# Causal mask in an attention and mixture-of-depths kernel: from TensorE matmuls on the scores to GpSimd selects on the exponentials

## The diff under test

The four mask matmuls of a diagonal double step are gone, with the mask matrix, and every pair of score matmuls now releases its own exponential. A new item ("MK", d) stands in the plan right ahead of ("PV", d) if d is on the diagonal. In it GpSimd waits for each of the two exponentials and sets, in place in attb, the elements of the 128x128 diagonal block (of both heads) whose key is behind the query to zero, by an affine select. The products of a diagonal double step wait for these selects, by a count MASKS, instead of for the exponentials.

```diff
+def on_diagonal(d):
+    return DS[d][3] >= 2 * DS[d][1]
+
+MASKS = {}
+for _d in range(ND):
+    MASKS[_d] = MASKS.get(_d - 1, 0) + 2 * on_diagonal(_d)
...
                 plan += slot
+                if on_diagonal(d):
+                    plan.append(("MK", d))
                 plan.append(("PV", d))
...
-                            start=True, stop=not dg, tile_position=(hh * 64, 0))
-                    if not diag:
-                        mm.then_inc(sem["t_sc"], 1)
-                if diag:
-                    for s, kt, n0, dg in geometry(d):
-                        for hh in range(2):
-                            mm = e.matmul(out=PS[s % 2][:, hh * 512 + n0:hh * 512 + n0 + 128],
-                                          lhsT=maskT, rhs=ident_b, start=False, stop=True)
-                        mm.then_inc(sem["t_sc"], 1)
+                            start=True, stop=True, tile_position=(hh * 64, 0))
+                    mm.then_inc(sem["t_sc"], 1)

             def products(d):
                 r, qc, hp, m = DS[d]
                 g = group(r, qc, hp)
-                e.wait_ge(sem["a_ex"], 2 * d + 2)
+                if on_diagonal(d):
+                    e.wait_ge(sem["g_mk"], MASKS[d])
+                else:
+                    e.wait_ge(sem["a_ex"], 2 * d + 2)
...
             for it in PLAN:
                 kind = it[0]
-                if kind == "LL":
+                if kind == "MK":
+                    for s, kt, n0, dg in geometry(it[1]):
+                        e.wait_ge(sem["a_ex"], s + 1)
+                        a = attb[s % 4].rearrange("p (h q) -> p h q", h=2)[:, :, n0:n0 + 128]
+                        e.affine_select(out=a, in_=a, pattern=[[0, 2], [1, 128]], base=0, channel_multiplier=-1,
+                                        compare_op=ALU.is_ge, fill=0.0).then_inc(sem["g_mk"], 1)
+                elif kind == "LL":
```

More of the change, by code:

```diff
@@ L25 @@
 NHP = H // 2
-NEG = -30000.0
 NXB = 4
@@ L436 @@
 v_c v_cc v_pc v_rp v_ov v_hp v_bs v_ag v_mr v_x2 v_sc v_h2 v_s2 v_rk v_rr v_rq v_rp2 v_ri v_wc v_wd v_ca v_z v_fc v_nc v_b v_td v_ya v_yb
-g_io g_ln g_rs g_lg g_gn
+g_io g_ln g_rs g_lg g_gn g_mk
 d_c d_k0 d_k1 d_v0 d_v1 d_q0 d_q1 d_w0 d_w1 d_w2 d_w3 d_w4 d_w5 d_w6 d_w7
@@ L481, in build_program @@
         ident_b = sb("ident_b", [128, 128], BF16)
-        maskT = sb("maskT", [128, 128], BF16)
         ltm = sb("ltm", [128, 128], BF16)
@@ L607, in scores @@
                     e.wait_ge(sem[f"d_q{g % 2}"], 16 * (g // 2 + 1))
-                diag = geometry(d)[0][3]
                 for s, kt, n0, dg in geometry(d):
@@ L782, in vector @@
                             scalar2=None, op0=ALU.is_equal).then_inc(sem["v_c"], 1)
-            e.tensor_scalar(out=maskT, in0=iota, scalar1=iotac, scalar2=NEG,
-                            op0=ALU.is_gt, op1=ALU.mult)
             e.tensor_scalar(out=ltm, in0=iota, scalar1=iotac, scalar2=None, op0=ALU.is_lt)
```

## The program it belongs to

```python
# x: (32, 2048, 1024) f32; 16 heads of 64
def attn(x, w_qkv, w_proj):
    q, k, v = split_heads(x @ w_qkv)
    att = einsum('bhqd,bhkd->bhqk', q, k) / sqrt(64)
    att = where(tril(ones((t, t))), att, -inf)
    att = softmax(att, axis=-1)
    return einsum('bhqk,bhkd->bhqd', att, v) @ w_proj      # heads merged

def ffn(h, w_router, W1, b1, W2, b2):                      # top half of the tokens
    top_scores, top_idx = top_k(h @ w_router, 1024)
    sel = h[top_idx]
    upd = sigmoid(top_scores) * (gelu(sel @ W1 + b1) @ W2 + b2)
    return h.at[top_idx].add(upd)

x = x + layernorm(attn(layernorm(x)))
x = x + layernorm(ffn(layernorm(x)))
```

## The kernel as it stood

| | |
|---|---|
| time, median of 3 (lowest, highest) | 3375.36 us (3345.8, 3605.16) |
| profiled execution: own time, span | 3365.85 us, 3364.0 us |
| span of the 8 cores in it | 3325.6 to 3364.0 us |
| mean granted TensorE clock of the cores | 0.922 to 0.927 |
| busy, slowest core: PE / ACT / DVE / POOL | 2761.8 (82%) / 1651.8 (49%) / 1364.0 (41%) / 886.2 us (26%) |
| chain that ended last | PE 57%, DVE 12%, DMA 11%, issue 10%, ACT 5%, POOL 3% |
| mask matmuls (PE, line 623) | 1024 of 219 ns median in the records, 2% of the chain |
| exponentials (ACT, line 1131) | 1280, 1187.2 us, mean 983 ns |

### Its profile

One profiled execution on the slowest core, in us unless ns is written; L12 is line 12 of the kernel. 1 busy time (PEld: TensorE's weight loads), 2 busy tenths in 40 slices (PEclk: granted clock), 3 DMA queues, 4 the chain that ended last, 5 costly groups with the idle time before them and its releaser, 6 DMA issues.

```text
span 3364.0 us, 66112 instructions; the slowest of 8 cores (3325.6 to 3364.0 us)
## 1 busy us (share of the span) xinstructions
PE 2761.8 (82%) x22023; PEld 1391.0 (41%) x22023; DVE 1364.0 (41%) x2720; ACT 1651.8 (49%) x1930; POOL 886.2 (26%) x1447
## 2 busy tenths in 40 slices
PE   4978888776799899976789899987669997776995
PEld 2434444433344444433344444543334444433442
DVE  4454554457512413456622422445741312463222
ACT  3335777634445557733445556753344657721230
POOL 1323433233301311332311321233331112223211
PEclk9989999988899899988899999998789999688998
DMA  6768987543545655554455665656345554534663
GB/s 225 205 196 250 295 258 246 178 151 128 172 138 179 198 181 170 194 190 161 140 168 178 193 205 161 216 172 208 123 146 170 181 170 145 170 123 142 196 179 127
DMA packets 270339, 607.34 MB, mean 181 GB/s; under 512 B 31512, under 2 KB 89984, under 8 KB 269632
## 3 DMA queue, kind: packets, MB, share of 16 engines
q1 hardware_dynamic: 188368, 326.98, 33.3%
q0 software_dynamic: 81648, 276.13, 24.1%
HBM read 429.94 MB, written 173.05 MB: 179 GB/s over the span
## 4 chain that ended last, share of the span: by engine, by line
PE 57%; DVE 12%; DMA 11%; issue 10%; ACT 5%; POOL 3%; another core or an unknown queue 1%; DVEq 1%; SPq 0%; ACTq 0%; POOLq 0%
PE OV L739 13%; PE OV L751 12%; PE OV L702 8%; PE PS L613 6%; PE OV L718 6%; PE PV L638 5%; PE OV L687 4%; DVE st L773 4%; ACT attb L1131 3%; DMA xin<-x 3%; DMA gt<-h_d,idr 2%; PE PS L623 2%; DVE g_sel L820 1%; DMA stage<-w_qkv 1%; DMA qt<-q_d 1%
## 5 line engine op out<-in xcount | busy, mean ns | idle before, releaser
L1131 ACT ACTIVATE attb<-PS,cpool 128x1024 bf16<-128x1024 f32 (+3 forms) x1280 | 1187.2, 983 | 792.3 <-PE PS L623 417.1
L751 PE MATMUL OV<-zg,stage 128*128 128x512 bf16 x2048 | 473.0, 382 | 32.9 <-DVE g_ut L893 21.8
L613 PE MATMUL PS<-qt,stage 64*128 64x512 bf16 (+3 forms) x2560 | 394.3, 368 | 127.1 <-ACT attb L1131 112.5
L739 PE MATMUL OV<-g_sel,stage 128*128 128x512 bf16 x2048 | 447.7, 380 | 16.1 <-ACT zg L1177 13.2
L638 PEld LDWEIGHTS PV<-stage,attb 128*128 128x128 bf16 x8704 | 362.6, 101 | 224.2 <-issue 120.8
L638 PE MATMUL PV<-stage,attb 128*128 128x65 bf16 x8704 | 392.2, 198 | 76.4 <-DVE aot L837 75.1
L702 PE MATMUL OV<-h1T,stage 128*128 128x512 bf16 x1152 | 298.2, 407 | 56.9 <-DVE ao L848 21.1
L1195 POOL TENSOR_SCALAR lcol<-st 128x1 f32<-128x1 f32 x160 | 45.9, 287 | 1113.2 <-DVE st L776 1110.2
L1177 ACT ACTIVATE zg<-OV,b1c 128x512 bf16<-128x512 f32 x256 | 175.5, 687 | 323.4 <-PE OV L739 323.3
L751 PEld LDWEIGHTS OV<-zg,stage 128*128 128x128 bf16 x2048 | 191.7, 98 | 288.7 <-issue 83.5
L739 PEld LDWEIGHTS OV<-g_sel,stage 128*128 128x128 bf16 x2048 | 198.8, 98 | 260.3 <-issue 25.6
(11 more groups left out here) (156 smaller groups left out, 2859.6 us busy)
## 6 DMA issues: line engine op xcount, KB each, us to landing
stage<-w_t SPq DMA_DIRECT2D x512, 256.0 KB
stage<-wqk_t SPq DMA_DIRECT2D x144, 256.0 KB
xin<-x POOLq DMA_DIRECT2D x60, 512.0 KB
xr<-x POOLq DMA_DIRECT2D x60, 512.0 KB
x_d<-xr POOLq DMA_DIRECT2D x60, 512.0 KB, 4.0
y<-pf POOLq DMA_DIRECT2D x60, 512.0 KB
v_d<-vst POOLq DMA_DIRECT2D x32, 528.0 KB
stage<-v_d SPq DMA_DIRECT2D x32, 528.0 KB
```

Source lines behind the costliest of these rows:

```text
L613: mm = e.matmul(out=PS[s % 2][:, hh * 512 + n0:(hh + 1) * 512], lhsT=kt_[g % 2][hh * 64:hh * 64 + 64, kt * 128:(kt + 1) * 128], rhs=qt[g % ...
L739: mm = e.matmul(out=ov, lhsT=wt[:, ci * 128:(ci + 1) * 128], rhs=selT[:, ci * 512:(ci + 1) * 512], start=(ci == 0), stop=(ci == NC - 1))
L751: mm = e.matmul(out=ov, lhsT=wt[:, f8 * 128:(f8 + 1) * 128], rhs=zg[:, ft * 512:(ft + 1) * 512], start=(ft == 0), stop=(ft == NF - 1))
L1131: e.activation(out=attb[s % 4].rearrange("p (h q) -> p h q", h=2)[:, :, n0:512], in_=PS[s % 2].rearrange("p (h q) -> p h q", h=2)[:, :, n0 ...
```

## Expected

TensorE was taken to bound the attention stretch, ScalarE's exponentials close behind. Stalls of 493 us, against 102 us of masks and 150 us absorbed, gave about +240 us on 3365: 3600 us predicted, between 3430 and 3800.

## On the chip

The edit cost 17.6% of the run time.

The changed kernel took 3944 to 3963 us, 1.176 times the kernel before (95% interval 1.162 to 1.190): about 590 us slower. The forecast was 3600 us, at most 3800. The direction was right and the size was not.

A forecast was written before the change was run, and what follows sets the result against it.

The forecast's parts named there:

- mechanism and direction: Diagonal attention steps: products wait for GpSimd's in-order queue, masks behind everything the slot gave it; 0.82 chance of slower.
- the 0.45 us estimated: Two selects per diagonal step on GpSimd: 0.45 us each for a read and a write, estimated from a 0.30 us memset.
- the size of the stalls: Products of the 256 diagonal steps waiting for GpSimd: costs of 493 us in total.
- The sum: Costs in diagonal steps: 335 us, 105 us and 53 us, 493 us together, against 102 us of masks and 150 us absorbed.
- the price of the side items: Diagonal steps with statistics or stores of other kinds ahead on GpSimd: 70 steps at 1.5 us, 105 us.
- the price of a store: Diagonal steps whose slot ends in a K or Q unit: copy, store and two selects stall products about 3.1 us.
- what the mask matmuls were worth: Four mask matmuls leave TensorE in each of 256 diagonal double steps, 0.40 us for four: 102 us saved.
- what other idle time absorbs: Idle time elsewhere (waits for ScalarE, gathers, evacuations) absorbs an estimated 150 us, because other engines catch up during a stall.

## Review

### Why the size was missed

**The main cause of the slowdown.** The products of a diagonal step were tied to a point in GpSimd's in-order queue behind the statistics, gathers and stores of the slot. With only that wait added to the kernel before, and neither a select nor a mask matmul changed, it took 1.1445 times as long, of the 1.176 of the change; with the selects moved ahead of the slot in the same queue the changed kernel took 1.024. The products of the changed kernel waited 712 us for GpSimd in 179 places, while GpSimd was busy 26% of the span.

**Right: mechanism and direction.** The prediction said that the products would now wait for GpSimd's queue and not for the selects' own duration. Both runs above show it. The selects took 0.42 us against the 0.45 us estimated.

**Wrong: the size of the stalls.** The sum had 335 us for 110 steps with a store of a K or Q tile ahead, at 3.1 us, 105 us for 70 steps with other items ahead at 1.5 us each, and 53 us for the rest at 0.7 us: 493 us, 1.9 us a step (110 times 3.1 is 341, a slip of 6 us). Measured were 712 us in 179 stalls of 4.0 us. The counts of steps were nearly right: by the plan 114 steps have a store of a K, Q or V tile ahead, 76 only side items (statistics, gathers, loads, other stores), and 66 nothing. What failed is the price of the side items. With each stall of the trace put to its step of the plan, the 30 steps with a store and no side item stalled 3.0 us each. Steps with a store and side items stalled 78 times, 4.4 us each; steps with side items alone 41 times, 4.7 us each, 193 us against the 105 us forecast; steps with nothing in the slot, which wait for what earlier steps left in the queue, 30 times, 2.9 us each, 87 us against 53 us. With the wait alone the four means are 2.3, 3.7, 4.1 and 2.8 us, without the 0.8 us of selecting.

Moving the selects says the same. Behind the side items and ahead of the stores the kernel took 3670 us (a single execution), against 3434 us with them ahead of both and about 3950 us behind both; the waits of the products for GpSimd were 484, 186 and 712 us. So the side items cost 236 us of time and 298 us of waits, the stores 280 us and 228 us.

An item of statistics on GpSimd waits for VectorE, which does its own list in order: in one case TensorE stood 18.04 us for a select that stood behind a reciprocal root, the root behind VectorE's statistics, and those behind its ranking of tokens. The page of the kernel before shows this wait, in the first step of the reciprocal roots (busy us, mean ns, idle before):

```profile
L1195 POOL TENSOR_SCALAR lcol<-st 128x1 f32<-128x1 f32 x160 | 45.9, 287 | 1113.2 <-DVE st L776 1110.2
```

That harmless idle time was the warning, and the prediction did not use it: whatever is put behind such a wait inherits it.

**In part luck: the price of a store.** The prediction read its 3.1 us from one step of the kernel before, whose products began at 1708.40 us of the timeline. That step is not on the diagonal: it has 16 product matmuls, where the two diagonal steps of a group have 14 and 6. So it was not one that the change touches, and that 3.1 us fits the 3.0 us measured with a store alone was not secured by the reading.

**Missing: the clock.** The sum priced the work of TensorE as unchanged. The granted clock was 0.92 before, 0.88 with the wait alone and 0.87 with the change. With the wait alone TensorE's busy time grew from 2761.8 to 2914.4 us for the same matmuls: 153 us of the 490 us between the two spans (3364.0 and 3854.1). What it had done before the clock fell was idle: behind a stall of 7.01 us, 16 matmuls of 512 columns took 4.72 us, and 3.62 us ahead of it. The granted clock was 1.00 (2.4 GHz) ahead of that stall and 0.50 (1.2 GHz) at the start of the 16, with 0.43 us from one matmul to the next.

That idling is the cause and not a companion was shown by filling the stalls of the changed kernel with 354 us of matmuls on zeros: the clock came back to 0.912 to 0.918, and the K and Q matmuls took 414 ns, against 439 ns with the wait alone and 407 ns before. TensorE's busy time without the filler was 2722.7 us, near the 2697.9 us that the same matmuls take when nobody waits for the selects. In spite of the added work the time was 3927 us (a single execution), no longer than the change's 3944 us. The Trainium skill, in TensorE: Matmul & The Clock Gate, Part 1, section What's actually happening, says that the throttled state is the default and activity releases it; by that rule stalls cost twice, and the runs agree, with 0.87 against 0.92.

**Wrong: what the mask matmuls were worth.** 102 us, 0.40 us in each of 256 steps, were put against the costs. With no mask at all the kernel took 0.991 of before (0.976 to 1.007), and with the selects running but nobody waiting 0.993 (0.987 to 0.999): 24 us by the second. The term failed in two places. Taking the masks out lowered TensorE's busy time by 64 us only (2761.8 to 2697.9 us), presumably since the matmuls around them are pipelined and overlap with them. And not all of that left the span: TensorE then waited 82.1 us for the PSUM of the products where it had waited 75.1 us, and 31.6 us for V copies where it had waited 23.9 us.

**About right: what other idle time absorbs.** Estimated at 150 us. The products of V in the kernel before and in the kernel with the wait alone (busy us, mean ns, idle before):

```profile
L638 PE MATMUL PV<-stage,attb 128*128 128x65 bf16 x8704 | 392.2, 198 | 76.4 <-DVE aot L837 75.1
```

```profile
L652 PE MATMUL PV<-stage,attb 128*128 128x65 bf16 x8704 | 409.2, 202 | 609.3 <-POOL tok L1230 592.9 <-issue 9.1 <-DVE aot L851 7.2
```

With the wait alone the idle time ahead of the products grew from 76.4 to 609.3 us, but the whole idle time of TensorE only from 602.2 (3364.0 less 2761.8) to 939.7 us (3854.1 less 2914.4): 533 less 338, so 195 us absorbed.

**The ledger** of the kernel with the wait alone: 533 us of new idle, less 195 us absorbed, plus 153 us of slower matmuls, is 491 us, against 490 us measured. It must close, since a span is busy time plus idle time and the 195 us is what is left over; it says how large each part is and does not test the parts. From there to the changed kernel it is 3 percent more, about 110 us: the selects' 0.84 us in each step that waits (179 of them, 150 us), less what the mask matmuls give back. That last split was worked out and not isolated by a run. Against the forecast, the stalls were 219 us dearer (712 and 493), the clock cost 153 us that the sum did not have, and the mask matmuls gave 78 us less back; 45 us more were absorbed. These come from different runs, the stalls from a trace with a granted clock of 0.81, and add up to 405 us, where the time missed the forecast by about 350 us.

**What stays open.** With the selects ahead of the slot 186 us of waits and 2.4 percent (0.9 to 3.9) remain; one such wait was seen to stand behind the items of the slot before, and how the rest divides between that and the 0.84 us of selecting was not tried. What stalls of a given length cost in clock was not measured either.

### What to carry to other kernels

When work moves to an engine with little to do, ask where in its queue the work will stand and what every item ahead of it waits for. A busy share of 26% says nothing on that; the idle column of that engine's groups does. Put such an item as early in the queue as its input allows: here that alone was worth 15 of 18 percent, and still did not make the change pay. And price a new stall of TensorE with the slower matmuls that follow it: here 153 us on 338 us of net idle.

### What was not expected of the hardware

That 12 matmuls of 260 columns with zeros as moving operand, ahead of a wait, hold the granted clock at 0.91 to 0.92 where it is 0.87 without them, and cost no time in the one execution measured. And that 512 selects of 128x256 on GpSimd, 203 us in the changed kernel, do not slow the kernel measurably: 0.993 of before with them, 0.991 without.
